# First layer without the drain memset of the gather engine between two tiles

## The chip, the cores and the metric

The kernel runs on one core of a Trainium2 chip, as one program of four stages. Its time is the device time of one execution, in microseconds; the median of three runs is given. One further execution was profiled, and every row of a trace below is from that one. The engines are called as the profile calls them: PE is TensorE, PEld its weight loads, DVE is VectorE, ACT is ScalarE, POOL is GpSimd, SP is SyncE.

## What is computed

The input x holds 16 images of 64 channels and 56 x 56 pixels, in float32. Four layers follow, each of the form x = x + layer(group norm(x)):

- L0, an attention over the 3136 pixels of an image: keys are the normalised pixels, scores are clipped at zero and squared, the values are a normalised linear map of the pixels.
- L1, a deformable 3 x 3 convolution: a small convolution gives for each pixel and each of 9 taps an offset in y and x and a mask; at each shifted position the four neighbouring pixels are read, weighted bilinearly and by the mask, added, and the nine samples go through a 576 to 64 matrix.
- L2, a diagonal LSTM in two directions.
- L3, another deformable convolution, with more elaborate positions.

The part that matters here is the sampling of L1, in the reference:

```python
sampled = (hh * hw)[:, None] * gather(y0, x0) + (hh * lw)[:, None] * gather(y0, x0 + 1) \
        + (lh * hw)[:, None] * gather(y0 + 1, x0) + (lh * lw)[:, None] * gather(y0 + 1, x0 + 1)
sampled = sampled * mask[:, None]
return jnp.einsum('nckhw,ock->nohw', sampled, wk)
```

## The kernel before

Images are taken in pairs, the 64 channels of both on 128 partitions; there are 8 pairs. A pair's 3136 pixels are cut into 7 chunks of 448 pixels. The first stage of the program ("first layer", tiles named b_) does L0 and L1 together: while the attention of pair i runs, L1 of pair i - 1 is sampled beside it. So its first round is attention alone (pair 0), then come seven rounds of both, and a last round samples pair 7 and writes the skewed images for the LSTM beside that. The other stages are a short skew, the LSTM (l_), and the "last layer" (d_), which is L3 and uses the same function `sampled_layer` without attention (`att` is None there).

Sampling goes by tiles: a chunk of both images is 896 pixels, 7 tiles (TPC) of 128 pixels, one pixel to a partition. A table in HBM holds for each padded pixel a row of 256 floats, the four neighbours of 64 channels. For each tile and each of the 9 taps POOL issues one indirect DMA (line 421) that fetches 128 such rows by the indices in IU into the buffer GB[g]; there are four buffers (G_BUFS), tile t uses buffer t modulo 4. A gather counts up `gathered[g]`.

DVE takes the tiles in order. For each it waits for the nine gathers of the tile, multiplies by the corner weights (`weigh_corners`), adds the two columns (line 897) and then the two rows (line 904), which gives the sample and counts `samples_ready`. In the first layer the multiplication is two operations (line 891): the left half with weights W4 that lie in PSUM, the right half with weights W2 ("right_w") that lie in SBUF. In the last layer it is one operation with all weights in PSUM (line 886). Between tiles 2 and 3 of a chunk DVE also works out positions and indices of the next chunk, which counts `coords_ready`.

PE turns each sample by transposes (line 539), ACT copies the result out of PSUM (700, 701), and after seven tiles PE applies the taps (549). In the rounds with attention, PE and ACT go over 25 blocks of keys for each chunk (517 and 527 on PE, 691 and 694 on ACT), and one tile is turned at every third block, from the fifth on. At a chunk's end DVE adds the attention's result to the input (927) and the sampling's result to its own (922).

On POOL the order is written out: per pair a wait for the table (`table_written`, from SP); per chunk a wait for the indices (`coords_ready`); per tile a memset of one column of a tile named DRAIN (415), a wait until that memset is done (`pool_drained`, 416), a wait for the sample that last used the buffer (`samples_ready`, 417: three tiles back for tiles 0 to 2 of a chunk, seven for tile 3, four for tiles 4 to 6), and the nine gathers. `wait_apart` is a wait followed by a no-operation, so that the wait is an instruction of its own (lines 58 and 59 in the profile). The gap between two pairs on POOL comes from SP, which writes the next table; that needs the finished attention of all chunks.

Of the kernel before, what the change touches and what calls it, by code (L numbers as in the profile page):

```python
# [35 lines left out]
TPC = 2 * CH // P  # L36
# [19 lines left out]
def wait_apart(eng, sem, value):  # L56

    eng.wait_ge(sem, value)  # L58
    eng.nop(nofuse=True)  # L59
# [71 lines left out]
def sampled_layer(nc, sem, PS, K, tag, x, xin, hs, out, tables, groups, taps, adaptive, pairs, att=None, xs=None):  # L131
# [17 lines left out]
    with ExitStack() as ctx:  # L149
        def sb(name, shape, dt=F32):  # L150
            return ctx.enter_context(nc.sbuf_tensor(tag + name, shape, dt))

        def sm(name):
            return sem(tag + name)
# [14 lines left out]
        DRAIN = sb("drain", [P, 1])  # L169
# [18 lines left out]
        pool_drained = sm("pool_drained")  # L188
# [49 lines left out]
        def rounds(eng, prepare, body):  # L238

            if att:
                body(0, None, 0, None, None)
                with eng.Fori(1, pairs) as i:
                    body(i, i - 1, 0, (i - 1) * PREPS + 1, (i - 1, 0, (i - 1) * PREPS))
                body(None, pairs - 1, 0, (pairs - 1) * PREPS + 1, (pairs - 1, 0, (pairs - 1) * PREPS))
            else:
                prepare(0, 0, 0)
                with eng.Fori(0, pairs // 2 - 1) as u:  # L250
                    for b in (0, 1):
                        m = 2 * u + b
                        body(None, m, b, m * NCH + 1, (m + 1, 1 - b))
                m = pairs - 2
                body(None, m, 0, m * NCH + 1, (m + 1, 1))
                body(None, m + 1, 1, (m + 1) * NCH + 1, None)
# [123 lines left out]
        @block.gpsimd  # L380
        def _(pool):
            pool.memset(OW[:, :, :], 0.0).then_inc(zeroed, 1)  # L382
            pool.memset(OB[:, :], 0.0).then_inc(zeroed, 1)
            pool.memset(OM[:, :], 0.0).then_inc(zeroed, 1)

            pool.sem_inc(g_ready, 1)
            pool.sem_inc(y_ready, 1)
            pool.sem_inc(y_stored, 1)
            pool.sem_inc(samples_ready, TPC)
            pool.sem_inc(samplesT_mm, 2)  # L390
            pool.sem_inc(samplesT_ready, 1)
            pool.sem_inc(conv_done, 1)
            pool.sem_inc(coords_ready, 1)
            pool.sem_inc(omT_mm, 1)
            pool.sem_inc(weighed, 1)
            if att:
                pool.sem_inc(skg_ready, 1)
                pool.sem_inc(right_ready, 1)
                pool.sem_inc(left_stored, 1)
                pool.sem_inc(right_stored, 1)  # L400
                pool.memset(WV[:, :], 0.0).then_inc(zeroed, 1)
                pool.sem_inc(relu_done, 1)
                pool.sem_inc(sum_done, A_BUFS)
                pool.sem_inc(xin_ready, 1)

            def body(i, m, b, q, nxt):
                if m is None:
                    return
                wait_apart(pool, table_written, m + 1)
                for j in range(NCH):  # L410
                    c = m * NCH + j
                    wait_apart(pool, coords_ready, q + j + 1)
                    for t in range(TPC):
                        g = t % G_BUFS
                        pool.memset(DRAIN[:, :], 0.0).then_inc(pool_drained, 1)  # L415
                        wait_apart(pool, pool_drained, c * TPC + t + 1)
                        wait_apart(pool, samples_ready, c * TPC + t + 1 - BACK[t] + TPC)
                        for k in range(TAPS):
                            n = (j * TPC + t) * TAPS + k
                            ix = IU[b][:, n:n + 1]  # L420
                            pool.indirect_dma_start(GB[:, g, k, :], None, tables[b],  # L421
                                                    bass.IndirectOffsetOnAxis(ap=ix, axis=0)).then_inc(gathered[g], 16)

            rounds(pool, lambda m, b, q: None, body)

        @block.tensor
# [943 lines left out]
```

## Time and profile before

| what | value |
|---|---|
| median of 3 runs | 12904.23 us (12899.38 to 12905.01) |
| profiled execution, its own time | 12872.68 us |
| its span, first to last instruction | 12870.3 us |
| PE, busy | 7437.1 us (58%) |
| DVE, busy | 6191.3 us (48%) |
| ACT, busy | 4765.7 us (37%) |
| POOL, busy | 7602.3 us (59%) |
| queue of the gathers (q0) | 338688 packets, 925.30 MB, 24.3% of 16 engines |

A span is measured from the first to the last instruction of the program. Busy time leaves out waits, semaphores and the issue of DMAs; for POOL an indirect DMA counts as busy while POOL works on it, and not while the data move. "Idle before" in a group is the time in which the engine stood ahead of the group's instructions, with what ended it; "issue" is idle time for which no other engine shows as the reason. The first layer goes from the start to about 6240 us of the span, the last layer from about 7640 us to the end.

### The profile page before, as it was taken

To read this page: it belongs to the slowest core of one execution; us is meant where nothing else is said; L and a number is where in the kernel's file an instruction comes from. 1 tells how busy PE (TensorE), PEld (TensorE's weight loads), DVE (VectorE), ACT (ScalarE), POOL (GpSimd) and SP (SyncE) were. 2 spreads that over 40 slices of the span, in tenths; PEclk is the share of its full clock that TensorE was granted. 3 is DMA by queue.
4 is the path that set the end of the run, shared out by engine and by line. 5 is a ranking of instruction groups with operands and counts; after the bars stand their busy time and mean duration, and the time that the engine had idled before them with its cause. 6 is when DMAs were issued, how large, how long until landed. Compare 5 with 4: busy or idle time off the path is not lost. (4 is left out here: it accounts for less than half of the span.)

```text
span 12870.3 us, 114531 instructions
## 1 busy us (share of the span) xinstructions
PE 7437.1 (58%) x29878; PEld 2704.5 (21%) x29878; DVE 6191.3 (48%) x8575; ACT 4765.7 (37%) x7391; POOL 7602.3 (59%) x7857
## 2 busy tenths in 40 slices
PE   7887877878787877842399973323233332323232
PEld 2222222222222222211133321111111111111111
DVE  2445445454544445445366654454545454545444
ACT  6654655656464655521166641111111111111100
POOL 0375766757575766757300006777777777777776
PEclk9888888888888888866699985656565565656565
DMA  0132333323232333347533346343434343433332
GB/s 9 61 95 91 95 91 95 97 89 97 90 96 91 95 93 92 97 119 185 131 81 82 83 86 137 101 122 100 122 101 122 101 122 100 122 100 102 100 96 89
DMA packets 1169070, 1280.20 MB, mean 99 GB/s; under 512 B 795966, under 2 KB 924414, under 8 KB 1164670
## 3 DMA queue, kind: packets, MB, share of 16 engines
q0 software_dynamic: 338688, 925.30, 24.3%
q1 hardware_dynamic: 815710, 347.84, 11.4%
q10 hardware_dynamic: 14368, 3.21, 0.1%
q8 instruction: 167, 2.74, 0.1%
q14 instruction: 137, 1.12, 0.0%
HBM read 1080.00 MB, written 195.82 MB: 99 GB/s over the span
## 5 line engine op out<-in xcount | busy, mean ns | idle before, releaser
L421 POOL DMA_INDIRECT b_gathered<-table,b_iu x3528 | 3761.6, 1066 | 1305.8 <-issue 973.5
L421 POOL DMA_INDIRECT d_gathered<-table,d_iu x3528 | 3729.1, 1057 | 1303.2 <-issue 969.6
L539 PE MATMUL PS<-ident,d_sample 128*128 128x128 f32 (+1 forms) x1960 | 495.6, 415 | 3126.1 <-DVE d_sample L904 2979.8
L886 DVE TENSOR_TENSOR d_gathered<-d_gathered,PS 128x2304 f32<-128x2304 f32 x392 | 1001.1, 2554 | 1615.4 <-DMA d_gathered<-table,d_iu 1605.4
L517 PE MATMUL PS<-b_key 64*128 64x448 f32 (+1 forms) x5600 | 1580.6, 646 | 9.3 <-ACT b_values L685 6.8
L691 ACT ACTIVATE b_weights<-PS 128x896 f32<-128x896 f32 (+1 forms) x1400 | 1268.6, 906 | 685.4 <-PE PS L517 684.0
L527 PE MATMUL PS<-b_weights,b_values 128*64 128x448 f32 (+1 forms) x5600 | 1455.6, 605 | 6.2 <-ACT b_weights L694 6.0
L700 ACT ACTIVATE d_sampleT<-PS 128x512 f32<-128x512 f32 x392 | 233.2, 595 | 3237.7 <-PE PS L539 3237.7
L891 DVE TENSOR_TENSOR b_gathered<-b_gathered,PS 128x1152 f32<-128x1152 f32 x392 | 530.6, 1354 | 1739.0 <-DMA b_gathered<-table,b_iu 1729.3
L694 ACT ACTIVATE b_weights<-b_weights 128x896 f32<-128x896 f32 (+1 forms) x1400 | 1330.3, 950 | 44.4
L539 PE MATMUL PS<-ident,b_sample 128*128 128x128 f32 (+1 forms) x1960 | 406.4, 355 | 1160.5 <-DVE b_sample L904 1154.1
L539 PEld LDWEIGHTS PS<-ident,d_sample 128*128 128x128 f32 (+1 forms) x1960 | 326.6, 200 | 3273.2 <-issue 3034.7
L1161 PE MATMUL PS<-l_x_and_h,l_gate_weights 128*64 128x448 f32 x3584 | 774.0, 552 | 5.6 <-DVE l_gate_bias L1226 5.6
L382 POOL MEMSET d_ow<- 128x576 f32 x1 | 0.6, 577 | 1275.5 <-POOLq L1054 1275.5
L415 POOL MEMSET b_drain<- 128x1 f32 x392 | 46.1, 118 | 1115.4 <-SPq L59 1047.9
L700 ACT ACTIVATE b_sampleT<-PS 128x512 f32<-128x512 f32 x392 | 230.8, 589 | 1122.0 <-PE PS L539 1121.8
L517 PEld LDWEIGHTS PS<-b_key 64*128 64x128 f32 (+1 forms) x5600 | 463.5, 200 | 850.8 <-issue 850.8
L1193 ACT ACTIVATE l_gates<-PS,l_gate_bias 128x448 f32<-128x448 f32 x896 | 519.1, 631 | 254.1 <-PE PS L1169 242.3
L549 PE MATMUL PS<-d_sampleT,d_wk 128*64 128x448 f32 (+1 forms) x1120 | 582.0, 672 | 47.1 <-ACT d_sampleT L701 47.1
L539 PEld LDWEIGHTS PS<-ident,b_sample 128*128 128x128 f32 (+1 forms) x1960 | 266.0, 170 | 1429.8 <-issue 1429.8
L897 DVE TENSOR_TENSOR b_gathered<-b_gathered 128x1152 f32<-128x1152 f32 x392 | 532.1, 1357 | 11.6
L897 DVE TENSOR_TENSOR d_gathered<-d_gathered 128x1152 f32<-128x1152 f32 x392 | 532.1, 1357 | 11.6
(225 smaller groups left out, 9877.7 us busy)
## 6 DMA issues: line engine op xcount, KB each, us to landing
b_gathered<-table,b_iu POOLq DMA_INDIRECT x3528
d_gathered<-table,d_iu POOLq DMA_INDIRECT x3528, 2.8
l_x_and_h<-xs SPq DMA_DIRECT2D x224, 224.0 KB, 3.9
hs<-l_hT SPq DMA_DIRECT2D x224, 224.0 KB, 3.0
d_h<-hs SPq DMA_DIRECT2D x32, 1554.0 KB, 27.8
table<-b_table_rows SPq DMA_DIRECT2D x208, 128.0 KB, 1.9
table<-d_table_rows SPq DMA_DIRECT2D x208, 128.0 KB, 2.4
xs<-b_key SPq DMA_DIRECT2D x14, 1568.0 KB, 18.1
```

Of the source, the lines that this page charges most:

```text
L421: pool.indirect_dma_start(GB[:, g, k, :], None, tables[b], bass.IndirectOffsetOnAxis(ap=ix, axis=0)).then_inc(gathered[g], 16)
L517: mm = pe.matmul(PS[0:keys(k), 2 * (k % S_BUFS) + a, 0:CH], KEY[r, 0, k * P:k * P + keys(k)], KEY[r, 0, j * CH:(j + 1) * CH], start=True, ...
L527: mm = pe.matmul(PS[a * C:(a + 1) * C, 4, 0:CH], VT[0:n, k, a * C:(a + 1) * C], AW[0:n, k % A_BUFS, a, :], start=(k == 0), stop=(k == QT - 1),
L539: mm = pe.transpose(PS[0:n, 5 + 2 * (s // 4), (s % 4) * P:(s % 4 + 1) * P], S[:, t % 2, s * P:s * P + n], K.ident[:, :])
L549: mm = pe.matmul(PS[a * C:(a + 1) * C, 7, 0:CH], WK[0:n, s, :], ST[0:n, s, a * CH:(a + 1) * CH], start=(s == 0), stop=(s == 4), skip_group ...
L691: act.activation(AW[0:n, k % A_BUFS], PS[0:n, 2 * (k % S_BUFS):2 * (k % S_BUFS) + 2, 0:CH], ACT.Relu).then_inc(relu_done, 1)
L694: act.activation(AW[0:n, k % A_BUFS], AW[0:n, k % A_BUFS], ACT.Square).then_inc(squared, 1)
L886: v.tensor_tensor(g4, g4, w4, ALU.mult).then_inc(weighed, 1)
L891: ins = v.tensor_tensor(h, h, w.unsqueeze(3).to_broadcast([P, TAPS, 2, C]), ALU.mult)
L897: v.tensor_tensor(gx[:, :, 0:P], gx[:, :, 0:P], gx[:, :, P:2 * P], ALU.add).then_inc(weighed, 1)
L1161: pe.matmul(PS[ROW[d], g, 0:HALF], A[:, d, g, 0, :], R[:, b, d, lo:lo + HALF], start=True, stop=False, skip_group_check=True)
L1193: act.activation(GS[:, half, g, :], PS[:, g, 0:HALF], ACT.Tanh if g == 2 else ACT.Sigmoid, bias=GBIAS[:, g:g + 1]).then_inc(gate_ready, 1)
```

## The change

In the first layer (`att` is set) the memset of DRAIN and the wait for it are no longer issued. In the last layer both stay. The wait for `samples_ready` and the gathers stay in both. Nothing else changes; the memset's tile and semaphore are still declared.

```diff
                     wait_apart(pool, coords_ready, q + j + 1)
                     for t in range(TPC):
                         g = t % G_BUFS
-                        pool.memset(DRAIN[:, :], 0.0).then_inc(pool_drained, 1)
-                        wait_apart(pool, pool_drained, c * TPC + t + 1)
+                        if not att:
+                            pool.memset(DRAIN[:, :], 0.0).then_inc(pool_drained, 1)
+                            wait_apart(pool, pool_drained, c * TPC + t + 1)
                         wait_apart(pool, samples_ready, c * TPC + t + 1 - BACK[t] + TPC)
                         for k in range(TAPS):
                             n = (j * TPC + t) * TAPS + k
```

## Rows read from the trace of the kernel before

**Rows 1.** The page, busy tenths of POOL in 40 slices of the span:
```profile
POOL 0375766757575766757300006777777777777776
```

**Rows 2.** Busy time by stretch: one attention pair, last pair, attention alone:
```profile
core 0: us, PE busy (x) PEld busy (x) DVE busy (x) ACT busy (x) POOL busy (x), PEclk, DMA share, GB/s
2695.00:3425.00 730.00, 569.15 (x2117) 192.94 (x2116) 340.09 (x414) 412.02 (x563) 474.96 (x490) 0.85 0.31 93
5589.00:6235.00 646.00, 178.65 (x548) 80.84 (x546) 329.98 (x428) 110.97 (x171) 486.17 (x489) 0.59 0.67 168
160.00:440.00 280.00, 274.70 (x1192) 74.58 (x1190) 3.73 (x6) 263.91 (x300) 0.00 (x0) 1.00 0.00 1
```

**Rows 3.** Groups of instructions on POOL: busy, mean ns | idle before, releasers:
```profile
L421 POOL DMA_INDIRECT b_gathered<-table,b_iu x3528 | 3761.6, 1066 | 1305.8 <-issue 973.5 <-POOL b_drain L415 331.3 <-DVE b_sample L904 0.9
...
L415 POOL MEMSET b_drain<- 128x1 f32 x392 | 46.1, 118 | 1115.4 <-SPq L59 1047.9 <-DVE b_w_hi L838 67.5
```

**Rows 4.** Waits of PE: seven chunks of a pair, then its first chunk:
```profile
PE PS L539 <- DVE b_sample L904: 98.7, 24, 5.6
...
PE PS L539 <- DVE b_sample L904: 5.1, 1, 5.1
```

**Rows 5.** Line 927, ends of six chunks of attention with sampling:
```profile
L927 DVE TENSOR_TENSOR b_x<-b_x_att,PS x6: 620/621/622, 2889.0 to 3346.5; 128x448 f32 x6
```

**Rows 6.** Line 927, ends of seven chunks of the first pair:
```profile
L927 DVE TENSOR_TENSOR b_x<-b_x_att,PS x7: 620/621/623, 157.9 to 439.2; 128x448 f32 x7
```

**Rows 7.** Timeline of POOL in one tile: start us, us, instruction [idle before]:
```profile
3033.27 0.11 POOL L415 MEMSET b_drain<- 128x1 f32 x1
3034.28 0.94 POOL L421 DMA_INDIRECT b_gathered<-table,b_iu  x1 [0.90 <-POOL b_drain L415]
3035.52 0.95 POOL L421 DMA_INDIRECT b_gathered<-table,b_iu  x1 [0.30 <-issue]
3036.77 1.73 POOL L421 DMA_INDIRECT b_gathered<-table,b_iu  x1 [0.30 <-issue]
3038.81 1.09 POOL L421 DMA_INDIRECT b_gathered<-table,b_iu  x1 [0.31 <-issue]
```

**Rows 8.** Lines 59 and 415, POOL's sequencer and memset at a chunk's boundary:
```profile
L59 POOLq EVENT_SEMAPHORE  x1: 17/17/17, 1502.4 to 1502.4; - x1
...
L415 POOL MEMSET b_drain<- x1: 118/118/118, 1510.3 to 1510.3; 128x1 f32 x1
```

**Rows 9.** Timeline of VectorE (DVE) in that tile:
```profile
3035.06 1.35 DVE L891 TENSOR_TENSOR b_gathered<-b_gathered,PS 128x1152 f32<-128x1152 f32 x1 [7.97 <-DMA b_gathered<-table,b_iu]
3036.33 1.35 DVE L891 TENSOR_TENSOR b_gathered<-b_gathered,b_right_w 128x1152 f32<-128x1152 f32 x1
3037.72 1.36 DVE L897 TENSOR_TENSOR b_gathered<-b_gathered 128x1152 f32<-128x1152 f32 x1
3039.20 0.76 DVE L904 TENSOR_TENSOR b_sample<-b_gathered 128x576 f32<-128x576 f32 x1
```

**Rows 10.** Timeline of POOL in a second tile:
```profile
3046.14 0.12 POOL L415 MEMSET b_drain<- 128x1 f32 x1
...
3050.91 1.30 POOL L421 DMA_INDIRECT b_gathered<-table,b_iu  x1 [0.30 <-issue]
3052.51 1.08 POOL L421 DMA_INDIRECT b_gathered<-table,b_iu  x1 [0.30 <-issue]
```

**Rows 11.** Timeline of VectorE (DVE) in the second tile:
```profile
3048.76 1.35 DVE L891 TENSOR_TENSOR b_gathered<-b_gathered,PS 128x1152 f32<-128x1152 f32 x1 [8.80 <-DMA b_gathered<-table,b_iu]
3050.03 1.35 DVE L891 TENSOR_TENSOR b_gathered<-b_gathered,b_right_w 128x1152 f32<-128x1152 f32 x1
```

**Rows 12.** Line 421: ns min/median/max of a gather, and landings:
```profile
L421 POOL DMA_INDIRECT b_gathered<-table,b_iu x3528: 940/946/4217, 509.2 to 6234.5; - x196
...
DMA to landing us min/median/max: 2.6/2.8/9.5
```

**Rows 13.** Waits of VectorE in the seven chunks of a pair:
```profile
DVE b_gathered L891 <- DMA b_gathered<-table,b_iu: 209.2, 34, 8.8
```

## The prediction, made before the changed kernel ran

> **What bounds the kernel now.** I began with the 40 slices of the page: GpSimd (POOL) is at 5 to 7 tenths through the first layer and again through the last one [rows 1]. Only the first layer loses something, so I took one pair of its images and its last pair [rows 2]. With attention beside it a pair takes 730 us and POOL is busy for 475, PE for 569; neither share says which is the bound. The groups of POOL do: 3528 gathers, 3761.6 us of work and 1305.8 us of idle ahead of them, and nearly all of that is "issue" or the drain memset; the line for a sample that was late is 0.9 us in the whole layer [rows 3]. So within a pair POOL never waits for another engine: it gathers, pauses, and gathers on. The one thing that it waits for is SyncE, when the table of the next pair is not yet written (1047.9 us ahead of the memsets) [rows 3]. PE is on the other side: in the seven chunks of one pair it waits 24 times, 98.7 us in all, for a sample [rows 4]. Chunks end every (3346.5 - 2889.0) / 5 = 91.5 us, those of the first pair, which has no sampling yet, every (439.2 - 157.9) / 6 = 46.9 us [rows 5, 6]. Hence the 56 chunks of sampling in the first layer go at the pace of the gathers, in the last pair too, where PE is busy for 178.65 of 646 us [rows 2].
>
> **Removed: memset and wait.** Inside a tile, one gather follows the other after 0.30 us, eight times a tile [rows 7]. That is 392 x 8 x 0.305 = 956.5 us of the 1305.8. What is left, 349.3 us, stands at the tile boundaries, with 46.1 us of memsets [rows 3]: 395.4 us for 392 boundaries, 1.009 us each. Eight of these open a pair; there the wait for the table and the latency of the first gather stay, and I count no gain. The other 384 I put at 0.305 us, the gap inside a tile, because the next tile's gathers can be queued while the last ones run. The trace shows that the POOL sequencer gets that far ahead: at a chunk's boundary the wait for the coordinates was passed at 1502.4, and the memset behind it ran at 1510.3, when the gathers still queued had ended [rows 8]. The memset itself starts with no idle time after the last gather, and the first gather comes 0.90 us after it: that is the price of refilling an empty queue [rows 7]. So the saving is 395.4 - 8 x 1.009 - 384 x 0.305 = **270 us**. No instruction is added. The wait that stays, for the sample that frees the buffer, asks for a tile three, four or seven back; the same condition, and 0.9 us now [rows 3]. It will be read some microseconds earlier, but samples are finished some 7 us after their gathers (3033.27 to 3039.20 + 0.76) [rows 7, 9], and three tiles are 37 us. The bounds of this term: nothing, if the pause stays in another form, and 384 x 1.009 = 387 us if the gathers joined without a gap.
>
> **Moved: where the gathers stand against VectorE.** A gather takes 0.95 us, but 1.73 when it starts at 3036.77 [rows 7]. VectorE is then in the second half of the weighing, both operands in SBUF, from 3036.33 to 3037.68 [rows 9]. The gather ends 0.82 us after that. The next starts at 3038.81, inside the column addition (3037.72 to 3039.08), and ends 0.82 after it. The half with its weights in PSUM (3035.06 to 3036.41) held nothing up: the gather of 3035.52 took 0.95. In the second tile, 3050.03 + 1.35 + 0.82 = 3052.20, and the gather of 3050.91 does end at 3052.21 [rows 10, 11]. So a gather that starts in a VectorE operation with two SBUF inputs waits for its end. With the median gather of 0.946 us the sum of this is 3761.6 - 3528 x 0.946 = 424 us, 1.08 a tile [rows 3, 12].
>
> Now the same tile without the pause. Its predecessor's last gather ended at 3033.27 and the weighing begins 1.79 us behind it, when the data land; a landing is 2.8 us after a gather's start in the median [rows 12], and the end of one gather's transfer overlaps the next gather already. So VectorE stays where it was. Gathers now start at 3033.57, 3034.82 and 3036.07; the third is ahead of 3036.33 and runs free, to 3037.02. The fourth starts at 3037.32, is held to 3037.68 and ends at 3038.50; the fifth starts at 3038.81. Before, 3038.81 was the start of the fourth. One whole slot of 1.25 us is won, 0.70 from the pause and **0.55 from the hold**.
> This does not hold everywhere. In the second tile the weighing began 2.62 us after the last gather (3048.76 - 3046.14): without the pause the starts are 3046.45, 3047.70, 3048.95 and 3050.20; the fourth is held to 3052.20, the fifth starts at 3052.51, as before [rows 10, 11]. Nothing is won at all. In a pair VectorE waits for landing data 34 times in 49 tiles [rows 13]; the rest begin when PE lets them, at a phase that I don't know. I count 0.55 us for 27 of 49 tiles (the landing-bound ones, less some late ones) in the seven pairs with attention: 7 x 27 x 0.55 = **104 us**, and zero for the last pair, where the DMA share is 0.67 against 0.31 [rows 2] and data land late. The bounds: all 424 us, and a loss. The worst phase would stop one gather for 1.35 us and the next for 0.23 (it starts 1.125 us behind the end of the first operation, the second ends 1.39 behind it), 1.58 a tile instead of 1.08: 392 x 0.50 = 196 us lost, less than the 270.
>
> The Trainium skill, in "SBUF — State Buffer", section "SBUF: two separate sides", calls this port an exclusive lock: of a VectorE operation with two SBUF inputs and a GpSimd operation that reads SBUF, the one that starts first has it for its whole length, and the other stands. The trace agrees for the gather and not for VectorE: the operation of 3036.33 began inside the gather of 3035.52 to 3036.47, 1.27 us behind its first half as in the second tile, and took 1.35 us as there [rows 7, 9, 11]. What the rule would make of the time is case B below.
>
> **Does another engine take over?** PE's waits for samples are 98.7 / 7 = 14.1 us a chunk, more than the (270 + 104) / 56 = 6.7 us that a chunk loses. In a pair's first chunk it waits only 5.1 us [rows 4], so there PE is late by a microsecond or two, which the following chunks absorb since POOL has four buffers. ACT is busy for 412 of 730 us [rows 2]. The gap between pairs runs from the last sample over attention and table, and stays. The last layer and the LSTM are not touched.
>
> **Sum.** 12,872.7 (the profiled execution, span 12,870.3) - 270 - 104 = 12,499 us. The median of the runs shown is 12,904.2, 31.5 above it: **12,530 us**.
>
> **Rivals.**
> *B, the pause alone.* The hold costs what it costs now, because VectorE has to wait too: the third gather, ahead of it, would keep the weighing back until 3037.02. That would end at 3038.37, the fourth gather at 3039.19, and the fifth would start at 3039.50 instead of 3038.81 + 1.09 + 0.30 = 3040.20, 0.70 us won and not 1.25. Data that land later do the same on average (the second tile wins nothing, others a slot). 12,904 - 270 = 12,634 us. For it: the second tile. Against it: the operation of 3036.33, which no gather kept back, and the median landing. This is the case that the Trainium skill's rule above would make.
> *C, the pause stays.* Behind a wait the first gather is not queued until the former ones are done. Then 0.85 of 1.009 us remain (idle after the memset, mean 331.3 / 376 = 0.88 [rows 3]), and as the third gather then starts inside the operation as before, the slot does not move: 12,850 to 12,904, I say 12,900. Against it: the wait passed eight microseconds ahead.
> *D, PE loses its clock.* Its place is the attention chunk. The granted clock is 0.85 with attention and sampling, 0.59 in the last pair, where PE is mostly idle, 1.00 in attention alone [rows 2]. PE's part of a chunk is 91.5 - 14.1 = 77.4 us. If the new rhythm brought 0.59, that would be 77.4 x 0.85 / 0.59 = 111.5 us: 49 x 20 = 980 us slower, 13,880. It decides against the change from 77.4 x 0.85 / 91.5 = 0.72 downwards. Against it: fuller stretches have the higher clock, and this change fills PE.
>
> **Chances.** Forecast 0.58 (its own range 12,470 to 12,590), B 0.25 (12,590 to 12,670), C 0.09, D 0.03, others 0.05. The range 12,480 to 12,670 leaves out C, D and the others. A measurement of this kernel tells 0.2%, 26 us, from no change: faster 0.88, same 0.08, slower 0.04.
>
> **What would show it.** Of the drain memset only the last layer's 392 are left; idle ahead of the first layer's gathers falls from 1305.8 to about 1080; their mean duration from 1066 to about 1037 ns (1066 says B, and idle near 1290 says C); chunks every 85 us; PE's waits for samples in a pair at half; the waits for SyncE at 1048 as they are; clock 0.85 or more. I am wrong if POOL waits for samples, if gathers run longer, or if the gaps at boundaries are not 0.3.

## The result, and the profile after

The changed kernel took 12,529.5 us (median of 8 runs, 12,515.6 to 12,539.3), the kernel before 12,904.2 us (8 runs): a ratio of 0.971 (95% interval 0.970 to 0.9721), 375 us less. The profiled execution's span is 12,534.8 us. It differs from that of the kernel before by only 335.5 us: the execution profiled before was 31.5 us short of its median, and this one took 7 us more than its own. In this execution the last layer also took longer, though its code is the same (its gathers took 3745.2 us here and 3729.1 there). What the change did is therefore read in the first layer.

The groups of POOL, from the list by line (busy us, mean ns | idle before, and what ended it), of the kernel after, beside [rows 3]:

```profile
L422 POOL DMA_INDIRECT d_gathered<-table,d_iu x3528 | 3745.2, 1062 | 1305.0 <-issue 968.2 <-POOL d_drain L416 330.7 <-DVE d_sample L905 6.1
L422 POOL DMA_INDIRECT b_gathered<-table,b_iu x3528 | 3669.3, 1040 | 2201.3 <-issue 2115.0 <-DVE b_w_hi L839 68.0 <-DVE b_sample L905 18.3
L416 POOL MEMSET d_drain<- 128x1 f32 x392 | 46.3, 118 | 126.8 <-DVE d_w_hi L839 126.8
```

The first layer's memset is gone. Its 1115.4 us of idle time, the waits for the tables, now stand ahead of the gathers, nearly all under "issue". So the sums are to be compared: idle and memsets were 1305.8 + 1115.4 + 46.1 = 2467.3 us and are 2201.3, **266 us less**; the work of the gathers was 3761.6 us and is 3669.3, **92 us less**. Together that is 358 us.

The same place in the rhythm as [rows 7, 9]: one tile of an attention pair in which the last gather of the tile before ended at 2878.12 (POOL first, then VectorE):

```profile
2877.17 0.94 POOL L422 DMA_INDIRECT b_gathered<-table,b_iu  x1 [0.31 <-issue]
2878.42 0.95 POOL L422 DMA_INDIRECT b_gathered<-table,b_iu  x1 [0.30 <-issue]
2879.67 0.95 POOL L422 DMA_INDIRECT b_gathered<-table,b_iu  x1 [0.30 <-issue]
2880.92 0.95 POOL L422 DMA_INDIRECT b_gathered<-table,b_iu  x1 [0.30 <-issue]
2882.18 1.16 POOL L422 DMA_INDIRECT b_gathered<-table,b_iu  x1 [0.30 <-issue]
2883.64 1.09 POOL L422 DMA_INDIRECT b_gathered<-table,b_iu  x1 [0.30 <-issue]
2885.04 0.95 POOL L422 DMA_INDIRECT b_gathered<-table,b_iu  x1 [0.30 <-issue]
```

```profile
2879.89 1.35 DVE L892 TENSOR_TENSOR b_gathered<-b_gathered,PS 128x1152 f32<-128x1152 f32 x1 [6.73 <-DMA b_gathered<-table,b_iu]
2881.17 1.35 DVE L892 TENSOR_TENSOR b_gathered<-b_gathered,b_right_w 128x1152 f32<-128x1152 f32 x1
2882.55 1.36 DVE L898 TENSOR_TENSOR b_gathered<-b_gathered 128x1152 f32<-128x1152 f32 x1
```

The tile boundary is 0.30 us like every other gap. The third gather starts at 2880.92, 0.25 us ahead of VectorE's right half, and takes 0.95 us; the fourth is caught and ends at 2881.17 + 1.35 + 0.82; the fifth starts 5.52 us behind the last gather of the tile before. In the kernel before it was the fourth that started there (3038.81 - 3033.27 = 5.54).

The pace of the chunks (line 928, the ends of seven chunks), beside [rows 5]:

```profile
L928 DVE TENSOR_TENSOR b_x<-b_x_att,PS x7: 620/621/623, 2661.9 to 3167.8; 128x448 f32 x7
```

The waits of PE for samples in the seven chunks of that pair, and in its first chunk, beside [rows 4]:

```profile
PE PS L540 <- DVE b_sample L905: 70.0, 20, 5.3
...
PE PS L540 <- DVE b_sample L905: 1.2, 1, 1.2
```

That pair and the last pair by windows, with the columns of [rows 2]:

```profile
2564.00:3246.00 682.00, 553.98 (x2114) 187.87 (x2115) 339.90 (x414) 409.79 (x563) 456.33 (x442) 0.88 0.33 100
5264.00:5879.00 615.00, 175.95 (x546) 80.19 (x544) 325.75 (x419) 108.73 (x167) 480.78 (x441) 0.59 0.71 177
```

Chunks end every (3167.8 - 2661.9) / 6 = 84.3 us instead of 91.5. PE still waits for samples, 10 us a chunk, so the gathers still set the pace; its granted clock rose from 0.85 to 0.88.

### The profile page after: what moved, and what is told of

The parts are those of the page before. It is cut to its first block and busy times, and to the rows that moved or that the text cites. A ratio compares the mean times of both kernels' runs of the same rounds, so it can differ in the third digit from the quotient of the medians.

```text
span 12534.8 us, 113600 instructions
## 1 busy us (share of the span) xinstructions
PE 7346.2 (59%) x29878; PEld 2673.8 (21%) x29878; DVE 6190.3 (49%) x8575; ACT 4752.2 (38%) x7391; POOL 7482.0 (60%) x7465
## 3 DMA queue, kind: packets, MB, share of 16 engines
q14 instruction: 130, 1.06, 0.0%
## 5 line engine op out<-in xcount | busy, mean ns | idle before, releaser
L422 POOL DMA_INDIRECT b_gathered<-table,b_iu x3528 | 3669.3, 1040 | 2201.3 <-issue 2115.0
L422 POOL DMA_INDIRECT d_gathered<-table,d_iu x3528 | 3745.2, 1062 | 1305.0 <-issue 968.2
L518 PE MATMUL PS<-b_key 64*128 64x448 f32 (+1 forms) x5600 | 1533.0, 628 | 8.1 <-ACT b_values L686 5.6
L540 PE MATMUL PS<-ident,b_sample 128*128 128x128 f32 (+1 forms) x1960 | 376.8, 335 | 900.2 <-DVE b_sample L905 888.3
L892 DVE TENSOR_TENSOR b_gathered<-b_gathered,b_right_w 128x1152 f32<-128x1152 f32 x392 | 529.9, 1352 | 0.0
L528 PEld LDWEIGHTS PS<-b_weights,b_values 128*64 128x64 f32 (+1 forms) x5600 | 299.3, 142 | 1037.2 <-issue 1037.2
```

Of the source, the lines that this page charges most:

```text
L422: pool.indirect_dma_start(GB[:, g, k, :], None, tables[b], bass.IndirectOffsetOnAxis(ap=ix, axis=0)).then_inc(gathered[g], 16)
L518: mm = pe.matmul(PS[0:keys(k), 2 * (k % S_BUFS) + a, 0:CH], KEY[r, 0, k * P:k * P + keys(k)], KEY[r, 0, j * CH:(j + 1) * CH], start=True, ...
L528: mm = pe.matmul(PS[a * C:(a + 1) * C, 4, 0:CH], VT[0:n, k, a * C:(a + 1) * C], AW[0:n, k % A_BUFS, a, :], start=(k == 0), stop=(k == QT - 1),
L540: mm = pe.transpose(PS[0:n, 5 + 2 * (s // 4), (s % 4) * P:(s % 4 + 1) * P], S[:, t % 2, s * P:s * P + n], K.ident[:, :])
L892: ins = v.tensor_tensor(h, h, w.unsqueeze(3).to_broadcast([P, TAPS, 2, C]), ALU.mult)
```

## Experiments

Three theories were to be told apart. The one of the prediction: a boundary cost 0.7 us because the wait let POOL's queue run empty, and beside that each tile's rhythm starts anew where a VectorE operation with two SBUF inputs lets a held gather go, so that the length of a pause counts in slots. Rival 1: the memset itself costs the time. Rival 2: only the sum of pauses counts, and holds go in proportion to the time of the operations that hold. The runs fall into four groups, each on one chip, in which the kernel before took 12,904, 12,869, 12,858 and 12,870 us; kernels are compared by their ratio to it in the same group.

**The memset kept, the wait gone.**

```diff
+                        if att:
+                            wait_apart(pool, pool_drained, c * TPC + t + 1)
+                            pool.memset(DRAIN[:, 1 * g:1 * g + 1], 0.0).then_inc(pool_drained, 1)
```

(`pool_drained` starts at 2, so that the wait is for the memset of the tile before the last; DRAIN has four columns, and each tile writes column g. The rest of the edit, which keeps the last layer as it was, is left out here.)

> The changed kernel with the memset put back in the first layer, but without the wait behind it: the memset only waits for the memset of the tile before the last one, long done, and each tile of four writes a column of its own. POOL's queue is then never empty at a tile boundary. Theory (the price of the boundary is the refilling of an empty queue, and where VectorE's operation with two SBUF inputs holds a gather the rhythm starts anew at its end): boundaries of about 0.118 + 0.305 = 0.42 us instead of 1.01 before and 0.305 after; the third gather of a tile still starts ahead of the hold, so landing-bound tiles lose nothing: 12,530 to 12,555. Rival 1 (the memset itself, not the wait, costs the 0.7 us a boundary): 12,850 or more. Rival 2 (no hold shift, each 0.118 us counts): 12,530 + 384 x 0.118 = 12,575.

12,500.2 us, 0.9714 of before (0.970 to 0.9727): the changed kernel's ratio. A boundary in its trace:

```profile
2874.14 0.94 POOL L426 DMA_INDIRECT b_gathered<-table,b_iu  x1 [0.30 <-issue]
2875.08 0.12 POOL L418 MEMSET b_drain<- 128x1 f32 x1
2875.39 0.95 POOL L426 DMA_INDIRECT b_gathered<-table,b_iu  x1 [0.19 <-issue]
```

The memset runs inside the gap: 2875.08 to 2875.39 is 0.31 us, as without it. I had expected 0.42. Rival 1 falls: the whole 0.7 us came from the wait, and the memset cost nothing.

**Pauses of three lengths, with the queue full.** The same kernel with a wider memset, 192, 384 and 640 columns for each tile (`DRAIN[:, 640 * g:640 * g + 640]`).

> As the run with the memset and no wait, but the memset writes 640 columns; by the trace (576 columns 0.577 us, 896 columns 0.843) it takes some 0.63 us. So POOL pauses about 0.63 + 0.305 = 0.93 us at a boundary with its queue full, nearly as long as the 1.01 us of the kernel before with its queue empty. Theory (the length of the pause counts, and from about 0.6 us on the third gather of a tile is caught in VectorE's operation, which costs the slot): 12,870 to 12,905, gathers at a mean of 1.06 us again. Rival (the pause alone, no slot lost): 12,530 + 384 x 0.63 = 12,770 and gathers at 1.04 us. Rival (only an emptied queue costs): 12,530 to 12,560.

> As the run with the wide memset and no wait, with 384 columns. From the two runs with 1 and 640 columns (118 and 652 ns, gaps of 0.305 and 0.812 us at a boundary) a memset of 384 columns takes 0.44 us and leaves a gap of 0.60. Theory (hold and slot): the third gather of a landing-bound tile now starts 0.60 + 2 x 1.25 = 3.10 us behind the last gather, while VectorE's right half begins 1.7 to 1.95 + 1.27 = 3.0 to 3.2 us behind it: most tiles lose the slot; 150 to 280 us above the changed kernel, 0.983 to 0.993 of the kernel before, mean gather of the first layer 1.06 to 1.08 us. Rival (the length of the pause alone): 384 x 0.295 = 113 us above, 0.981, mean gather 1.04.

> The same with 192 columns: memset 0.28 us, gap 0.44. Theory (hold and slot): the third gather starts 2.94 us behind the last one, ahead of VectorE's right half in most tiles, and the pause is taken up where the rhythm starts anew: 10 to 45 us above the changed kernel, 0.973 to 0.975 of the kernel before, mean gather 1.02 to 1.04 us. Rival (the length of the pause alone): 384 x 0.135 = 52 us above, 0.976, mean gather 1.04.

The groups of the memset and of the gathers, for 192, 384 and 640 columns:

```profile
L426 POOL DMA_INDIRECT b_gathered<-table,b_iu x3528 | 3617.2, 1025 | 1023.5 <-issue 1018.6 <-DVE b_sample L909 4.9
L418 POOL MEMSET b_drain<- 128x192 f32 x392 | 108.1, 276 | 1113.7 <-SPq L59 1046.2 <-DVE b_w_hi L843 67.3
```

```profile
L426 POOL DMA_INDIRECT b_gathered<-table,b_iu x3528 | 3699.1, 1048 | 1022.2 <-issue 1017.6 <-DVE b_sample L909 4.6
L418 POOL MEMSET b_drain<- 128x384 f32 x392 | 171.0, 436 | 1115.2 <-SPq L59 1047.7 <-DVE b_w_hi L843 67.3
```

```profile
L426 POOL DMA_INDIRECT b_gathered<-table,b_iu x3528 | 3821.2, 1083 | 1021.0 <-issue 1018.0 <-DVE b_sample L909 3.0
L418 POOL MEMSET b_drain<- 128x640 f32 x392 | 255.4, 652 | 1111.0 <-SPq L59 1042.9 <-DVE b_w_hi L843 68.1
```

A memset is followed by 0.16 us, so the boundaries are 0.44, 0.60 and 0.81 us.

| boundary, us | what makes it | ratio to before | above the changed kernel (0.972), us | pause alone would be, us | gathers, us | third gather caught, of 384 |
|---|---|---|---|---|---|---|
| 0.305 | nothing, or the memset of one column | 0.971 to 0.972 | - | - | 3656.6 to 3669.3 | 15 to 22 |
| 0.44 | 192 columns | 0.9719 (0.9706 to 0.9732) | about 0 | 51 | 3617.2 | 13 |
| 0.60 | 384 columns | 0.9824 (0.981 to 0.9837) | 134 | 112 | 3699.1 | 106 |
| 0.81 | 640 columns | 0.9979 (0.9969 to 0.9988) | 333 | 195 | 3821.2 | 267 |
| 1.01 | memset and wait (before) | 1 | 356 to 375 | 270 | 3761.6 | 260 |

The last column counts, over the whole trace, the tiles behind a boundary inside a pair whose third gather starts in VectorE's right half and ends 0.82 us after it.

The cost is no straight line: the first 0.13 us a boundary are free, the last 0.2 (384 x 0.2 = 77 us) cost 27, and between 0.60 and 0.81 us 384 x 0.21 = 81 us cost some 200. With 192 columns the pause is 51 us longer in all and the gathers 39 to 52 us shorter: what is lost between the tiles comes back as a shorter hold, since the held gather is let go at the same moment. With 640 columns the third gather is caught (POOL, then VectorE):

```profile
3025.89 0.65 POOL L418 MEMSET b_drain<- 128x640 f32 x1
3026.70 0.95 POOL L426 DMA_INDIRECT b_gathered<-table,b_iu  x1 [0.16 <-issue]
3027.96 0.95 POOL L426 DMA_INDIRECT b_gathered<-table,b_iu  x1 [0.30 <-issue]
3029.22 1.85 POOL L426 DMA_INDIRECT b_gathered<-table,b_iu  x1 [0.30 <-issue]
3031.37 1.09 POOL L426 DMA_INDIRECT b_gathered<-table,b_iu  x1 [0.30 <-issue]
```

```profile
3028.89 1.35 DVE L896 TENSOR_TENSOR b_gathered<-b_gathered,b_right_w 128x1152 f32<-128x1152 f32 x1
```

It starts at 3029.22, 0.33 us after VectorE's right half, ends at 3028.89 + 1.35 + 0.82, and the fourth starts 5.48 us behind the last gather of the tile before, where it started in the kernel before. This run and the one with 192 columns speak for the slots and against rival 2. With 640 columns the queue was full too, so an emptied queue is not the only thing that costs. I had expected a boundary of 0.93 us there and gathers of 1.06 us; they were 0.81 and 1.083, and the time was as expected (12,870 to 12,905 is 0.997 to 1.000 of the 12,904 it was set against). With 192 columns I had expected 10 to 45 us above the changed kernel (0.973 to 0.975), and there was nothing.

The time of the run with 384 columns does not decide by itself: 134 us lie below the 150 to 280 that I expected, and the 112 of the pause alone (a ratio of 0.981) lie at the edge of its interval. Its trace does: its gathers took 30 to 42 us more than in the kernels with a boundary of 0.305 us, on top of the pause, and the third gather was caught in 106 tiles. I had most tiles lose the slot at a third start of 3.10 us behind the last gather. VectorE's right half begins 3.0 to 3.2 us behind it in the common case, and only a minority did.

**All weights in PSUM; all weights in SBUF.**

```diff
-                    w = W2[:, :, n - 2] if att and n >= 2 else W4[:, :, n]
+                    w = W4[:, :, n]          # all in PSUM; or W2[:, :, n] in the first layer, all in SBUF
```

(and the halves of `weigh_corners` read from the same place.)

> The changed kernel with all corner weights of the first layer in PSUM: the right half of the weighing (1.35 us) has then only one SBUF input and should hold no gather; column and row addition (1.36 and 0.76 us) still do. Theory (the rhythm starts anew at the end of an operation that holds): in the typical tile the fourth gather runs free but the fifth is held to the end of the column addition, so the gathers stand where they did: nothing in most tiles, some gain where PE sets VectorE's start: 12,470 to 12,530, mean gather 1.02 to 1.04 us. Rival (holds cost in proportion to the time of operations with two SBUF inputs, 3.47 us a tile now, 2.12 then, of 332 us of holds in the profile): 332 x 1.35 / 3.47 = 129 us less: 12,400.

> The changed kernel with all corner weights of the first layer in SBUF: both halves of the weighing have two SBUF inputs, 4.82 us a tile that can hold gathers instead of 3.47. Theory (the rhythm starts anew at the end of the last operation that holds): in the typical tile the third gather is held to 0.82 us after the right half begins or ends, and the fifth starts where it did or one slot (1.25 us) later at worst: 12,530 to 12,620. Rival (in proportion): 332 x 1.35 / 3.47 = 129 us more: 12,660.

12,495.9 us, 0.971 (0.9697 to 0.9723), with gathers of 1037 ns in the mean; and 12,506.8 us, 0.9717 (0.9704 to 0.973), with 1039 ns. Operations that can hold a gather went from 3.47 us a tile down to 2.12 and up to 4.82, and the time did not move in either. In proportion it would have been 129 us each way. With the weights in PSUM the fourth gather (2870.42) runs free, and the fifth is held by the column addition:

```profile
2870.42 0.95 POOL L422 DMA_INDIRECT b_gathered<-table,b_iu  x1 [0.30 <-issue]
2871.67 1.32 POOL L422 DMA_INDIRECT b_gathered<-table,b_iu  x1 [0.30 <-issue]
2873.30 0.95 POOL L422 DMA_INDIRECT b_gathered<-table,b_iu  x1 [0.30 <-issue]
```

```profile
2870.82 1.36 DVE L898 TENSOR_TENSOR b_gathered<-b_gathered 128x1152 f32<-128x1152 f32 x1
```

The last gather of the tile before ended at 2866.36. The sixth starts 6.94 us later; in the changed kernel it does so 2885.04 - 2878.12 = 6.92 us later. In the kernel before, the gather that starts there is the fifth (3038.81 + 1.09 + 0.30 - 3033.27 = 6.93). So in these tiles the end of the last hold sets the rhythm, and what lies ahead of it counts only by the number of gathers that fit in, five now instead of four.

**The last layer.** Three more kernels: memset and wait out of both layers; the pause kept there, but no operation with two SBUF inputs among those of a tile; and both. A fourth run was the changed kernel again.

```diff
-                    v.tensor_tensor(g4, g4, w4, ALU.mult).then_inc(weighed, 1)
+                    for lo, o in ((0, halves[:, :, 0:2, :]), (2, SUM4)):      # SUM4, SUMS: banks 2 to 4 of PSUM
...
+                    v.tensor_tensor(gx[:, :, 0:C], gx[:, :, 0:C], SUMS[:, :, 0:C], ALU.add)
+                    v.tensor_tensor(SUMS[:, :, C:P], gx[:, :, C:P], SUMS[:, :, C:P], ALU.add).then_inc(weighed, 1)
```

> The changed kernel with memset and wait taken out of the last layer too. Theory (POOL sets the pace there as well; a boundary falls from 1.005 to 0.305 us, and in landing-bound tiles the hold by the column addition costs one gather less): 391 x 0.70 = 274 us for the pause and 55 to 110 us for the hold, 330 to 385 us below the changed kernel on the same chip, about 0.944 of the kernel before; idle ahead of the last layer's gathers from 1305 to about 1075 us, mean gather from 1062 to 1030 to 1045 ns. Rival 1 (the pause alone): 274 us below, 0.950. Rival 2 (in the last layer another wait takes over: table, positions or PE): less than 200 us below, and POOL's idle time shows waits for DVE or SP.

> The changed kernel, with the pause kept in the last layer, but there the right half of the weighed corners goes to PSUM, so that column and row addition read one operand from SBUF and one from PSUM; the column addition becomes two operations of half the size. Theory (a gather is held by operations with two SBUF inputs alone): the holds of the last layer, 3745 - 3528 x 0.946 = 408 us in the changed kernel's profile, go but for those by the operations on positions and on whole images: mean gather 0.95 to 0.97 us instead of 1.062, the time 320 to 400 us below the changed kernel on the same chip, about 0.944 of the kernel before. Rival (gathers are long for another reason, the transfers or the landing of data): mean gather stays at 1.06, time within 0.3% of the changed kernel.

> Both at once: no memset and wait in either layer, and in the last layer the additions with one operand in PSUM. Theory: with no hold there is nothing to shift, so the pause is worth 391 x 0.70 = 274 us there and the holds 320 to 400 us; 600 to 670 us below the changed kernel, about 0.922 of the kernel before. Rival (DVE, PE or the tables bound the last layer from somewhere in between): less than 500 us below.

> The changed kernel as it is, on the chip of the other three, so that they can be set against it: 0.971 of the kernel before.

In this group the kernel before took 12,857.8 us, the changed kernel 12,501.4 (0.972, interval 0.9707 to 0.9733). Without the pause in the last layer: 12,170.2 (0.9463), 331 us less than the changed kernel. Without the holds: 12,185.9 (0.9475), 315 less. Without both: 11,925.1 (0.9272, interval 0.9259 to 0.9284), 576 less. The groups of the last layer's gathers in these three, in this order (where the memset is gone, the 127 us that stood ahead of it, a wait for the first indices, stand ahead of the gathers):

```profile
L419 POOL DMA_INDIRECT d_gathered<-table,d_iu x3528 | 3660.0, 1037 | 1207.5 <-issue 1063.2 <-DVE d_w_hi L836 127.3 <-DVE d_sample L902 17.0
```

```profile
L424 POOL DMA_INDIRECT d_gathered<-table,d_iu x3528 | 3415.6, 968 | 1304.2 <-issue 967.5 <-POOL d_drain L418 327.7 <-DVE d_sample L917 9.0
```

```profile
L421 POOL DMA_INDIRECT d_gathered<-table,d_iu x3528 | 3413.2, 967 | 1216.7 <-issue 1063.9 <-DVE d_w_hi L838 127.0 <-DVE d_sample L914 25.8
```

The holds measured by themselves: with one operand of every addition in PSUM the mean gather falls from 1059 ns (the changed kernel of the same group, 3734.5 us in all) to 968, and the 319 us that POOL saves are the 315 of the time. What is left above the free gather of 946 ns, 22 ns or 78 us in all, the trace puts down to operations on whole images: 20 gathers that start in the two additions of images (lines 770 and 773 of that kernel) or in the normalisation (line 778) last 76 us longer than 0.946 us each. So 319 of the 397 us by which the gathers were longer than that are holds by the additions of the tiles. With no hold to shift, the pause is worth 12,185.9 - 11,925.1 = 261 us; with the hold, 331. Where I missed: I had 320 to 400 us for the holds and 600 to 670 for both together. The pause came out at the low end too, and POOL now waits for samples at some places (25.8 us). The kernel without pause and holds beats both of this study.

## Why the prediction was right, and where it was not

- **POOL sets the pace of the first layer.** Right. Chunks went from 91.5 to 84.3 us, and PE still waits for samples.
- **The boundary falls from 1.009 to 0.305 us, 270 us.** Right: 266 in the sums of the profile. The reason given, a queue refilled after the wait, was tested: with the memset kept and the wait gone, the pause goes too.
- **The holds give 104 us, 0.55 in 27 of 49 tiles.** The mechanism was right, the tile above repeats the hand replay gather by gather (fourth 1.16 us against 1.18, fifth 1.09), but the size was off: 92 us. That it came so near is partly luck, as two errors offset each other. In the seven pairs with attention the third gather was caught in 243 tiles before and in 15 after, so the slot moved in 228 tiles and not in 7 x 27 = 189; the mean gain was 92 / 228 = 0.40 us and not 0.55. My count made no difference between the chunks, and the first chunk of a pair lost: its 63 gathers took 66.5 us before and 67.3 after in the pair of [rows 2]. The last pair, at which I had put nothing, gave nothing: 481.2 us of gathers before, 480.9 after. The bound for a loss, 196 us, was summed wrongly: a gather caught at the start of an operation of 1.35 us ends 0.82 us after it, 1.22 above 0.946, and the next, 1.39 + 0.82 - 1.125, is 0.14 above. That is 1.36 a tile instead of 1.58, and 392 x 0.28 = 110 us.
- **The sum, 374 us.** The first layer's profile has 358. The medians differ by 375 in the first group of runs and by 356 in a later one, so the agreement of 12,530 with 12,529.5 is closer than the terms deserve: that part is luck.
- **What would show it.** I wrote that idle ahead of the gathers would fall to 1080 us. It stands at 2201.3, since the waits for the tables moved to that row; without the 1115 us of the memset's row it is 1086. PE's waits in a pair fell from 98.7 to 70.0 us, not to half. I had PE late by a microsecond or two in a pair's first chunk; it still waits there, 1.2 us. Mean gather 1040 ns against 1037. Clock 0.88.
- **Case B, VectorE held by the gather.** It did not come about. The right half of 2881.17 began inside the gather of 2880.92 to 2881.87, 1.28 us behind its first half, and took 1.35 us. The Trainium skill, in "SBUF — State Buffer", section "SBUF: two separate sides", has whichever starts first keep the shared port for the whole instruction; here a VectorE operation kept the gather out, and a gather that was under way kept no VectorE operation out. Only where the two start within 0.04 us of each other does the gather run free and VectorE lose time, 0.07 us at most, as here with 384 columns (POOL, then VectorE):

```profile
591.75 0.95 POOL L426 DMA_INDIRECT b_gathered<-table,b_iu  x1 [0.30 <-issue]
```

```profile
591.74 1.41 DVE L896 TENSOR_TENSOR b_gathered<-b_gathered,b_right_w 128x1152 f32<-128x1152 f32 x1
```

  Case B had VectorE kept back by 3037.02 - 3036.33 = 0.69 us.
- **Case C, the pause stays.** No: all 384 boundaries inside pairs show the gap of 0.30 us.
- **Case D, PE's clock.** The granted clock went up, from 0.85 to 0.88, with PE busy for 554 of 682 us instead of 569 of 730.
- **The wait that stayed.** POOL was not delayed by samples: 18.3 us in 60 pieces, none longer than the 0.3 us of an ordinary gap.

## What to carry to other kernels

Where an engine works from a queue and sets the pace, a wait for its own last instruction can cost the time to fill the queue again (0.7 us a boundary here, behind a memset of 0.118 us); look for the gap behind the wait, not for the instruction's duration. When two engines hold each other up at fixed places of a rhythm, replay one period from the timeline before trusting a sum: a saved pause can be worth nothing, itself, or a whole slot, and what counts is how many gathers have started when the last hold of the period ends. Removing the holds (in the last layer, by moving one operand of every addition to PSUM) was worth 315 us there, about as much as removing the pause, 331.

## What the hardware showed beyond expectation

- A memset of one column (0.118 us) ahead of a gather is free: the gap between two gathers stays 0.305 us. Behind longer memsets the gather starts 0.16 us after their end (652 ns of memset, 0.81 us of gap; 276 ns, 0.44).
- A gather that starts more than about 0.04 us after a multiplication or addition of VectorE with two SBUF inputs began, and before it ends, ends 0.82 us after that operation, in every tile shown.
- Two SBUF inputs are not the only cause. The maximum of line 871 reads one tensor from SBUF, and in the changed kernel all 21 gathers that start in it are held; the reciprocal behind it reads one too, and of the 94 that start in it 93 take 0.96 us at most (POOL, then VectorE):

```profile
1199.51 1.36 POOL L422 DMA_INDIRECT b_gathered<-table,b_iu  x1 [0.30 <-issue]
1201.17 0.95 POOL L422 DMA_INDIRECT b_gathered<-table,b_iu  x1 [0.30 <-issue]
```

```profile
1199.42 0.63 DVE L871 TENSOR_SCALAR b_weights<-b_weights 128x896 f32<-128x896 f32 x1 [1.04 <-ACT b_weights L676]
1200.08 5.75 DVE L873 RECIPROCAL b_weights<-b_weights 128x896 f32<-128x896 f32 x1
```

  1199.42 + 0.63 + 0.82 is 1200.87, where the first of these gathers ends.
